# A second relation sum in which every seventh tile goes through the eight bases

**Profiler page.** How to read it: one execution, slowest core, us unless ns; L and a number is a source line. 1 busy time by engine, 2 the same in 40 slices (tenths; PEclk the granted TensorE clock), 3 DMA queues, 4 the chain that set the end, 5 groups by cost and what they waited for, 6 DMA issues and landing times. The chain is left out here.

```text
span 9306.4 us, 188665 instructions
## 1 busy us (share of the span) xinstructions
PE 7138.2 (77%) x38061; PEld 4810.9 (52%) x38181; DVE 6014.4 (65%) x20923; ACT 3135.7 (34%) x10551; POOL 6547.6 (70%) x6930
## 2 busy tenths in 40 slices
PE   6555546788797888877877757777577777899999
PEld 4222224333343434333333346666466666799999
DVE  6666645444444444456665567777677777799888
ACT  2222210000020000000000045556466555699998
POOL 3777777777716777767777677777577777477776
PEclk5555557666686666669899877787777777899999
DMA  4222224222254222222222132222222222222221
GB/s 120 89 85 89 85 79 101 55 55 55 54 225 103 55 55 55 54 55 55 54 54 54 50 62 61 61 61 61 50 61 61 61 61 61 83 53 52 53 53 51
DMA packets 326947, 637.93 MB, mean 69 GB/s; under 512 B 148074, under 2 KB 196373, under 8 KB 314392
## 3 DMA queue, kind: packets, MB, share of 16 engines
q0 software_dynamic: 220800, 413.59, 18.9%
q1 hardware_dynamic: 96916, 215.41, 7.0%
q10 hardware_dynamic: 8484, 1.48, 0.1%
HBM read 479.04 MB, written 150.92 MB: 68 GB/s over the span
## 5 line engine op out<-in xcount | busy, mean ns | idle before, releaser
L1195 POOL DMA_INDIRECT relsum_rows<-relation_table,tab_idx x1950 | 1840.0, 944 | 825.6 <-issue 381.7
L1254 PE MATMUL relsum_sums<-relsum_hot,relsum_rows 128*128 128x128 f32 x3900 | 1302.8, 430 | 525.3 <-DMA relsum_rows<-relation_table,tab_idx 472.3
L1254 PEld LDWEIGHTS relsum_sums<-relsum_hot,relsum_rows 128*128 128x128 f32 x3900 | 872.0, 270 | 1467.4 <-DMA relsum_rows<-relation_table,tab_idx 1413.8
L1059 POOL DMA_INDIRECT conv_rows<-tensor_table,src_idx x997 | 942.0, 945 | 407.1 <-issue 227.3
L1195 POOL DMA_INDIRECT gcnsum_rows<-x_table,src_idx x985 | 933.7, 948 | 329.9 <-issue 170.7
L1059 POOL DMA_INDIRECT gat1sum_rows<-gat_table,src_idx x977 | 926.1, 948 | 298.0 <-issue 227.8
L717 POOL DMA_INDIRECT records<-sort_recs,place_rows x968 | 927.0, 958 | 295.2 <-issue 295.2
L1059 POOL DMA_INDIRECT gat2sum_rows<-gat_table,src_idx x977 | 925.0, 947 | 297.9 <-issue 223.5
L1207 DVE TENSOR_SCALAR relsum_hot<-relsum_digits,dst_rel,w 128x128 f32<-128x128 f32 x1994 | 805.1, 404 | 421.6 <-issue 420.3
L1257 PE MATMUL relsum_streamed<-relsum_wide 128*128 128x512 bf16 x1874 | 1024.7, 547 | 0.0
L2292 ACT ACTIVATE conv_rows_attr<-conv_rows,conv_rec 128x64 f32<-128x64 f32 x2991 | 755.4, 333 | 50.8 <-SPq L2251 35.0
(11 more groups left out here) (422 smaller groups left out, 16047.4 us busy)
## 6 DMA issues: line engine op xcount, KB each, us to landing
relation_table<-table_row SPq DMA_DIRECT2D x30, 2048.0 KB, 6.3
relsum_rows_SP<-relation_table SPq DMA_DIRECT2D x2816, 0.5 KB
relsum_rows_ACT<-relation_table ACTq DMA_DIRECT2D x2816, 0.5 KB
relation_table<-sort_space SPq DMA_DIRECT2D x40, 1024.0 KB
gat1sum_side_rows<-gat_table SPq DMA_DIRECT2D x2560, 0.6 KB
gat2sum_side_rows<-gat_table SPq DMA_DIRECT2D x2560, 0.6 KB
relsum_rows<-relation_table,tab_idx POOLq DMA_INDIRECT x1950
place_lo_wide<-lo_rows SPq DMA_DIRECT2D x121, 256.0 KB
```

What stands on the lines that cost most here:

```text
L1059: pool.indirect_dma_start(bufs[:, t % depth, :], None, table, bass.IndirectOffsetOnAxis(ap=idx[:, t:t + 1], axis=0)).then_inc(landed[t % l ...
L1195: pool.indirect_dma_start(rows[:, t % depth, :], None, table, bass.IndirectOffsetOnAxis(ap=idx[:, t:t + 1], axis=0)).then_inc(landed[t % d ...
L1254: pe.matmul(bank[:, 0:P], tile_rows, hot[:, t % HOTS, :], start=True, stop=True).then_inc(s["multiplied"], 1)
```

**Old kernel.**

| | us |
|---|---|
| median of 3 runs | 9304.87 (9300.21 to 9306.11) |
| profiled execution, its own time | 9308.16 |
| its span | 9306.4 |
| PE busy | 7138.2 (77%) |
| DVE busy | 6014.4 (65%) |
| ACT busy | 3135.7 (34%) |
| POOL busy | 6547.6 (70%) |

**Computes.**

```
W   = einsum('rb,bdf->rdf', coeff, basis)     # 32 relations from 8 bases of 128x128
Hr  = einsum('nd,rdf->nrf', h, W)             # a table of 3750*32 rows of 128
msg = Hr[src, etype] * norm                   # one row per edge
agg = segment_sum(msg, dst)                   # first with relu after it, then without
```

**Modification.**

- In the second sum, 124 of the 997 tiles (24, 31, 38, ...) no longer gather from the second table. GpSimd gathers their rows of the hidden layer (`hidden_rows`, new in DRAM) while the second table is made. In the sum, each such tile is transposed, multiplied with the eight bases (two matmuls of 512 columns), weighted by VectorE and ScalarE with the coefficients of each edge's relation, and enters the sum as six multiplications into one PSUM bank.
- `second_table` first writes `hidden_rows`: relu, 30 transposes, copies, four stores, ahead of the table's first store.
- The unread multiplication leaves the second sum (it stays in the first).
- Tiles fetched row by row: 30 for 20 in the first relation sum, 16 for 24 in the second, 26 for 12 in the GCN sum, every 50th or 56th tile for every 80th.
- The mixing of the weights moves from `count_edges` into the first eight batches of `place_edges`, whose matmuls are regrouped. It makes the table over the batches that are left.

The core of the diff:

```diff
@@ -451,8 +426,6 @@
                                    hot_top[:, b % bufs, k // 4, :, k % 4], start=b + k == 0,
                                    stop=b == batches - 1 and k == CB - 1)
                 mm.then_inc(s["counted"], 1)
-                if 2 <= b < chunks + 2:
-                    mix(b - 2)
                 if b == 1:
...
-            def make_table(n):
-                blk, c = n // chunks, n % chunks
+            def make(n):
+                if n >= 2:
+                    pe.wait_ge(s["table_out"], n - 1)
+                if n < mixes:
+                    pe.matmul(out_ps[n % 2][:, :], coeff_t[:, :], basis[:, n * cols:(n + 1) * cols], start=True,
+                              stop=True).then_inc(s["table_made"], 1)
+                    return
+                blk, c = (n - mixes) // chunks, (n - mixes) % chunks
+                if n == mixes:
+                    pe.wait_ge(s["weights_in"], 16)
                 if c == 0:
                     pe.wait_ge(s["x_ready"], blk + 1)
-                if n >= 2:
-                    pe.wait_ge(s["table_out"], n - 1)
                 pe.matmul(out_ps[n % 2][:, :], x_t[:, blk % 2, :], weights[:, c * cols:(c + 1) * cols], start=True,
                           stop=True).then_inc(s["table_made"], 1)
...
-                left = list(table_chunks(b))
+                left = list(outputs(b))
                 pe.wait_ge(s["hot"], b + 1)
+                for k in range(SB):
+                    mm = pe.matmul(taken[j][:, k:SB, 0:BLKS], hot_lo[:, j, k, :], over_rows(hot_hi[:, j, k, :], SB - k),
+                                   start=k == 0, stop=True, skip_group_check=True)
+                mm.then_inc(s["added"], 1)
                 for k in range(SB):
                     pe.matmul(own[j][:, k, 0:BLKS], earlier[:, j, k, :], hot_hi[:, j, k, :], start=k == 0, stop=True,
                               skip_group_check=True)
-                    if k:
-                        pe.wait_ge(s["taken_copied"], b * (SB - 1) + k)
-                        pe.matmul(own[j][:, k, 0:BLKS], hot_lo_t[:, j, k, :], taken_in[:, k % 2, :], start=False, stop=True,
-                                  skip_group_check=True)
-                    pe.matmul(taken[j][:, 0:BLKS], hot_lo[:, j, k, :], hot_hi[:, j, k, :], start=k == 0, stop=True,
-                              skip_group_check=True).then_inc(s["added"], 1)
-                    if left and k in (2, 5):
-                        make_table(left.pop(0))
+                if left:
+                    make(left.pop(0))
+                pe.wait_ge(s["taken_copied"], b + 1)
+                for k in range(1, SB):
+                    pe.matmul(own[j][:, k, 0:BLKS], hot_lo_t[:, j, k, :], taken_in[:, j, k - 1, :], start=False, stop=True,
+                              skip_group_check=True)
                 pe.wait_ge(s["based"], b + 1)
                 for k in range(SB):
                     for digit in (high, low):
                         mm = pe.matmul(own[j][:, k, 0:BLKS], hot_lo_t[:, j, k, :], digit[:, j, :], start=False, stop=True,
                                        skip_group_check=True)
                 mm.then_inc(s["owned"], 1)
+                for n in left:
+                    make(n)
...
+            for q, nodes in enumerate(quads):
+                if q >= 2:
+                    act.wait_ge(s["turned"], q - 1)
+                act.activation(active[:, q % 2, 0:nodes.stop - nodes.start], hidden[:, nodes], ACT.Relu,
+                               bias=bias_sb[:, 0:1]).then_inc(s["active"], 1)
...
+            for q, nodes in enumerate(quads):
+                pe.wait_ge(s["active"], q + 1)
+                if q >= 2:
+                    pe.wait_ge(s["turn_kept"], q - 1)
+                for k in range((nodes.stop - nodes.start) // P):
+                    mm = pe.transpose(turn_ps[q % 2][:, k * P:(k + 1) * P], active[:, q % 2, k * P:(k + 1) * P], env.ident[:, :])
+                mm.then_inc(s["turned"], 1)
...
-            for h in range(2):
-                sp.sem_inc(stored[h], 16)
+            sp.sem_inc(stored[1], 16)
+            for q in range(1, len(quads), 2):
+                sp.wait_ge(s["turn_kept"], q + 1)
+                own = slice(quads[q - 1].start // P, quads[q].stop // P)
+                sp.dma_start(hidden_rows.rearrange("(b p) f -> p b f", p=P)[:, own, :], node_rows[:, own, :]).then_inc(s["rows_out"], 16)
+            sp.wait_ge(s["rows_out"], 16 * (len(quads) // 2))
+            sp.sem_inc(stored[0], 16)
...
+
+        @block.gpsimd
+        def _(pool):
+            pool.wait_ge(s["rows_out"], 16 * (len(quads) // 2))
+            for n, t in enumerate(bases.tiles):
+                pool.indirect_dma_start(bases.stash(n), None, hidden_rows,
+                                        bass.IndirectOffsetOnAxis(ap=env.src_idx[:, t:t + 1], axis=0)).then_inc(s["early_in"], 16)
+            pool.wait_ge(s["early_in"], 16 * len(bases.tiles))
...
+class ByBases(Beside):
+
+
+    FIRST, STEP, QUADS = 24, 7, 31
+    TURN, MULTIPLY, WEIGH, KIND_MADE, KIND, MIX = 7, 5, 4, 0, 5, 8
...
+        self.env, self.basis_in, self.coeff_in = env, inp["L0_gnn_basis2"], inp["L0_gnn_coeff2"]
+        self.count = 4 * self.QUADS
+        self.tiles = range(self.FIRST, self.FIRST + self.STEP * self.count, self.STEP)
+        self.places = [acc[:, 1, :]] + [flags[name][:, 0:GRPS * P].bitcast(F32) for name in ("goes_on", "reset", "lead")]
+        order = sorted([(t - self.TURN, "rows", n) for n, t in enumerate(self.tiles)]
...
+    def pe_at(self, pe, t):
+        s = self.s
+        n, q = self.turned_at(t, self.TURN), self.quad_at(t, self.KIND)
+        if n is not None:
+            pe.wait_ge(s["kept"], self.turn_no["rows", n])
+            pe.transpose(self.turn_ps[:, 0:P], self.stash(n), self.env.ident[:, :]).then_inc(s["turned"], 1)
+        if q is not None:
+            pe.wait_ge(s["kinds_made"], q + 1)
+            pe.wait_ge(s["kept"], self.turn_no["kinds", q])
+            pe.transpose(self.turn_ps[:, P:2 * P], self.kinds[:, :], self.env.ident[:, :]).then_inc(s["turned"], 1)
+        q = self.quad_at(t, self.MIX)
+        if q is not None:
+            if q == 0:
+                pe.wait_ge(s["loaded"], 16 * 5)
+            pe.wait_ge(s["kept"], self.turn_no["mix", q])
+            pe.matmul(self.turn_ps[:, 2 * P:2 * P + 4 * BASES], self.kinds_t[:, :], self.coeff[:, :], start=True,
+                      stop=True).then_inc(s["turned"], 1)
+        n = self.turned_at(t, self.MULTIPLY)
+        if n is not None:
+            pe.wait_ge(s["kept"], self.turn_no["rows", n] + 1)
+            pe.wait_ge(s["weighed_dve"], n)
+            pe.wait_ge(s["weighed_act"], n)
+            for j in range(2):
+                mm = pe.matmul(self.made_ps[j][:, :], self.rows_t[:, :], self.basis[:, 4 * j:4 * j + 4, :].rearrange("d b f -> d (b f)"),
+                               start=True, stop=True)
+            mm.then_inc(s["made"], 1)
+
+    def dve_at(self, dve, t):
+        s = self.s
+        q, n = self.quad_at(t, self.KIND_MADE), self.turned_at(t, self.WEIGH)
+        if q is not None:
+            dve.tensor_tensor(self.kinds[:, :].rearrange("p (k r) -> p k r", r=REL), over_columns(self.kind[:, 4 * q:4 * q + 4], REL),
+                              over_rows(self.env.iota_row[:, 0:REL], 4), ALU.is_equal).then_inc(s["kinds_made"], 1)
+        if n is not None:
+            dve.wait_ge(s["kept"], self.turn_no["mix", n // 4] + 1)
+            dve.wait_ge(s["made"], n + 1)
+            for b in range(2):
+                dve.tensor_scalar(self.halves[:, b, :], self.made_by(b), self.share_of(n, b), None, ALU.mult)
+            dve.drain()
+            for b in range(2):
+                last = dve.scalar_tensor_tensor(self.parts[:, b, :], self.made_by(2 + b), self.share_of(n, 2 + b), self.halves[:, b, :],
+                                                ALU.mult, ALU.add)
+            last.then_inc(s["weighed_dve"], 1)
+
+    def act(self, act):
+        s, multiplied = self.s, self.env.sig("sum_multiplied")
+        for t in range(USED):
+            n, q = self.turned_at(t, self.TURN), self.quad_at(t, self.KIND)
+            if n is not None:
+                act.wait_ge(s["turned"], self.turn_no["rows", n] + 1)
+                act.copy(self.rows_t[:, :], self.turn_ps[:, 0:P]).then_inc(s["kept"], 1)
+            if q is not None:
+                act.wait_ge(s["turned"], self.turn_no["kinds", q] + 1)
+                act.copy(self.kinds_t[:, :], self.turn_ps[:, P:2 * P]).then_inc(s["kept"], 1)
+            q = self.quad_at(t, self.MIX)
+            if q is not None:
+                act.wait_ge(s["turned"], self.turn_no["mix", q] + 1)
+                act.copy(self.share[:, q % 2, :], self.turn_ps[:, 2 * P:2 * P + 4 * BASES]).then_inc(s["kept"], 1)
+            n = self.turned_at(t, self.MULTIPLY)
+            if n is not None:
+                act.wait_ge(s["kept"], self.turn_no["mix", n // 4] + 1)
```

(128 more changed lines are left out.)

126 lines of the change are left out of this document (82 added, 44 removed).

**Forecast.** The prediction took GpSimd's gathers to pace the second relation sum and scatters to bound the placing. Gains of 100 + 12 + 17 + 25 less 15 made about 140 us, so 9165 us, range 9105 to 9235.

**Outcome.** Faster: a run takes 1.6% less time than it did.

The changed kernel took 9155.68 us (median of 8 runs, 9134.99 to 9164.24) against 9302.98 us before: a ratio of 0.984, 95% interval 0.9829 to 0.9851. Its span in the profile is 9153.3 us against 9306.4.

What follows compares the result with a forecast made beforehand.

Steps and rivals of the forecast that it cites:

- GpSimd's gathers set the pace: Second relation sum: GpSimd issues gathers at 1.246 us each; 116 leaving are worth 145 us if they keep the pace.
- The second sum: 145 us at the gathers' pace, put down as 100: Second relation sum: 116 gathers fewer would be 145 us at 1.246 us each; the stage's gain was put at 100.
- The coupling: Second relation sum: VectorE, 5.6 us per seven tiles plus some 1.3, close to its limit in an order coupled to TensorE's bursts.
- TensorE's clock: Second relation sum: a saturating TensorE was expected to earn the high clock; granted 0.65 there before, 0.91 in the GCN sum.
- The danger named: Second relation sum: without the unread multiplication TensorE stays slow, stage 1438 us for 1212, kernel near 9490; slower given 0.06.
- the slow price: TensorE's time for a 512-column multiplication as in the placing, 2.05 us, against 0.87 us in the second table.
- Counting: 25 us from 16 batches at 1.72 us: Counting: VectorE waited 1.72 us per batch for TensorE, which mixes in 16 batches; 25 us gain.
- First sum and GCN sum: 12 and 17 us: First relation sum and GCN sum: 10 and 14 gathers fewer, gaining 12 and 17 us.
- Placing: bound by its scatters: Placing: stays bound by its scatters; no gain or loss entered in the sum.
- The hidden rows ahead of the second table: 15 us: Ahead of the second table: the hidden rows cost about 15 us; the 124 early gathers hide under the table.

**Why the prediction was right.**

**The time.** 9165 us was forecast, 9105 to 9235 as the range; 9155.7 us was measured.

**The main cause of the gain.** In the second relation sum GpSimd's gathers set the pace, and 116 of them left it; 124 gathers are now issued while the second table is made, where GpSimd had stood 224.6 us waiting for that table. The stage went from 1218.4 to 1120.4 us. With that part alone put back (the sum and the table as before, all else changed) the kernel took 9243.3 us instead of 9155.7, and the stage 1218.2 us. Taking only the unread multiplication out of the kernel before left it at 9299.1 us against 9301.4, with the same 322 gathers in 400 us. And where the chain of VectorE and TensorE was shortened, as below, the stage came down to 1073 us, 145 less than before: the price of 116 gathers. So it was the gathers, and not the lighter TensorE by itself.

**The second sum: 145 us at the gathers' pace, put down as 100.** It gave 98.0. The reason given was that VectorE comes close to its limit in an order coupled to TensorE's bursts. The coupling stood up; the size was a guess, and that it came within 2 us is luck. Per seven tiles TensorE was busy 6.0 us, as estimated, and VectorE 4.9, with 1.4 of register loads beside it (about 6.9 was estimated for the two). Neither fills the 7.86 us that seven tiles took, where the gathers allow 7.3: the two engines wait for each other in turn. In that chain are VectorE's additions, one-hots and weighing, its 3.37 us of register loads once in 16 tiles, and TensorE's two basis multiplications. Adding into a fixed window, without the loads, gave 9103.5 us; half the basis work gave 9105.6 us; both ran at the gathers' pace, 1073 us for the stage. Doing the multiplications and the weighing one tile earlier, with the same work, gave 9176.9 us, but there TensorE still waited for VectorE, now for the addition behind the weighing. How the 47 us divide between the loads and the basis work isn't settled and can't be by taking away one of them, since both end at the same floor; the number of PSUM banks for the products, four where the kernel before had six, was not tried.

**TensorE's clock.** The prediction held that a saturating TensorE would earn the high clock. It didn't saturate: 307 busy us in 400, and 0.88 of the clock between the two levels of 1.2 and 2.4 GHz. The lower clock goes with VectorE's register loads: behind one of them TensorE had stood 2.23 us, the granted clock was 0.54 in the 6.3 us that followed, and its two basis multiplications took 3.18 us, where they took 1.88 in a stretch at 1.00. Of 88 such pairs in 700 us 20 took over 2.8 us, each within 10 us behind a load; with the fixed window, where VectorE loads nothing, it was 2 of 95, and the granted clock 0.93. So a load comes with two losses, the stall and the slower multiplications behind it. Standing still in sum doesn't tell the clock: in the same 700 us TensorE's multiplications waited 117.7 us in the kernel before, at 0.64, and 162.1 us in the changed one, at 0.88. What lowers it behind a load is not shown. The danger named, a TensorE at the slow price for the whole stage and 9490 us for the kernel, didn't come. In the kernel before without the unread multiplication the clock did fall to 0.50, but with nothing on TensorE that paced the stage.

**Counting: 25 us from 16 batches at 1.72 us.** 28.5 us. VectorE's waits for TensorE went from 31.2 to 1.9 us.

**First sum and GCN sum: 12 and 17 us, from 10 and 14 gathers at 1.246 us.** 12.3 and 17.8. The row-by-row fetches that replace them kept up at their shorter distance.

**Placing: bound by its scatters, no change.** 1259.1 and 1259.0 us, though it took over all the mixing.

**The hidden rows ahead of the second table: 15 us.** This term was mis-sized: 5.9 us. The eight groups of relu, transposes and copies took 10.4 us up to the table's first multiplication instead of 3.2, and the table itself wasn't held up: 207 us of multiplications against 209, with 124 gathers beside them.

**What to carry to other kernels.**

Work that one engine issues at a fixed pace is worth most when it can be moved into a stage where that engine waits: look for its longest single wait in the page, and ask what it could fetch by then. Price the substitute work as a chain, not engine by engine: here no engine was over 77% busy in the second sum, and the stage still fell behind the gathers' pace. When two things each bring back a whole loss, it is a floor under both that is being measured, and the waits of the engine that the floor feeds tell how far below it each has gone.

**What was not expected of the hardware.**

- Loading 16 window starts into VectorE's registers is 3.37 us in which VectorE does nothing else, 0.21 us a register. The Trainium skill, "Runtime: NRT & Kernel Launch", section "Instruction fetch mechanics", gives about 200 ns per register for TENSOR_LOAD. Here the kernel loads them from SBUF in the middle of a sum, and the number agrees.
- The busy share of TensorE doesn't tell its clock: 0.50 at 256 busy us in 400 and 0.65 at 325 in the kernel before without and with the unread multiplication, but 0.88 at 307 in the changed one. Why is not shown by these runs.
- In the second sum of the kernel before the first gathered row reached TensorE 19.1 us after the first gather was issued (2837.17 to 2856.23), in the changed kernel 4.1 us (2802.15 to 2806.24). Before, two lists of row numbers, stored element by element, were issued 0.2 us ahead of the first gather; after, one list was issued 4.4 us behind it. That the lists held the rows up is a reading and wasn't tried. It cost nothing, since GpSimd runs up to 24 tiles ahead.
